# Scores of the attention layer from stacked queries and keys, made in another layer's banks

## The diff under test

Layer 2's normalised rows, query and key are now made in BX1 and BY1, behind layer 1; the query's parts lie in layer 1's hT1, the key's in wp1, both written out to DRAM. From there six DMAs for each head pair gather a stack of 96 partitions: (query high, high, low) beside (key high, low, high). Three stacks are in turn. A score block is then one matmul over 96 partitions. The context has its own tile, hTc. The order of all steps comes from a table of times (sorted; only the order is used) in place of the list scheduler. Semaphores for setup steps are merged.

```diff
-        pT1 = sb("pT1", [P, 2, C, N], F32R)
-        qp = sb("qp", [P, 2, C, N], F32R)
-        kp = sb("kp", [P, 2, C, N], F32R)
+        hTc = sb("hTc", [P, 2, C, N], F32R)
+        stacks = [sb(f"stacks{k}", [P, 2, 2, N], F32R) for k in range(QS)]
+        pT1, qp, kp = hT1, hT1, wp1
+        qk_dram = nc.dram_tensor("qk_dram", (2, 2, P, 2, C, N), F32).ap()
...
+        PERIOD = 55.940
+        AT = dict(
...
+            rows_T=(0, 67.300, 87.877, 112.047, 177.550, 185.316, 265.192),
...
+            attend=(0, 104.340, 218.852, 223.749, 232.253, 234.976, 255.898), x2=(0, 106.960), q_hi_part=(0, 116.286),
+            q=(0, 117.913), k=(0, 118.005), q_hi=(0, 118.042), k_hi=(0, 118.879), q_lo=(0, 118.976), k_lo=(0, 121.790),
+            v=(0, 122.005), q_out=(0, 122.855), k_out=(0, 123.340), stack=(0, 125.517, 127.253, 127.311, 132.973),
+            v_a=(0, 127.505), scores=(0, 128.249, 135.317, 148.956, 160.175), v_r=(0, 128.389),
...
+            when = sorted((t + PERIOD * u + SHIFTED.get(u, 0.0), u, name, k)
+                          for name, (first, *times) in AT.items()
+                          for k, t in enumerate(times, first) if t is not None for u in range(B))
+            return [(name, k, u) for _, u, name, k in when]
...
         def rows_bank(t):
-            return (BX1, BX1, BA, BB, BX, BJ)[t]
+            return (BX1, BX1, BX1, BB, BX, BJ)[t]
...
+                def query_out(_, u):
+                    sp.wait_ge(q_lo, u + 1)
+                    if u >= 2:
+                        sp.wait_ge(s_done, (u - 1) * (HQ // 2))
+                    sp.dma_start(qk_dram[u % 2, 0], f(qp[:])).then_inc(q_stored, 16)
...
+                def stack(p, u):
+                    n = of(u, p, HQ // 2) - 1
+                    sp.wait_ge(q_stored, 16 * (u + 1))
+                    sp.wait_ge(k_stored, 16 * (u + 1))
+                    if n >= QS:
+                        sp.wait_ge(s_done, n - QS + 1)
+                    oc, r = 2 * p // 4, 2 * p % 4
+                    for j, parts in enumerate(PARTS):
+                        for k, part in enumerate(parts):
+                            src = qk_dram[u % 2, k].rearrange("(r d) t c n -> d r t c n", d=DH)[:, r:r + 2, part, oc, :]
+                            sp.dma_start(f(stacks[n % QS][j * DH:j * DH + DH, k]), src).then_inc(stacked[n % QS], 16)
...
                 def high_of_rows(t, u):
                     act.wait_ge(rows_T[t], u + 1)
                     if t == 0 and u:
-                        act.wait_ge(wh_done(0), u)
+                        act.wait_ge(q_stored, 16 * u)
+                    if t == 2 and u:
+                        act.wait_ge(v_done, u)
...
                 def high_of_mj(_, u):
                     act.wait_ge(mj_done, u + 1)
+                    if u:
+                        act.wait_ge(k_stored, 16 * u)
...
-                        columns_from(BB, hT2, wq, low).then_inc(q_done, 1)
+                        columns_from(BY1, hT2, wq, low).then_inc(q_done, 1)
                 def key(_, u):
                     pe.wait_ge(rows_lo[2], u + 1)
-                    columns_from(BA, hT2, wk, None).then_inc(k_done, 1)
+                    columns_from(BX1, hT2, wk, None).then_inc(k_done, 1)
                 def scores(p, u):
...
-                    for c in range(C):
-                        for n, (a, b) in enumerate(PARTS):
-                            for h in (2 * p, 2 * p + 1):
-                                r, oc = slice(DH * (h % 4), DH * (h % 4) + DH), h // 4
-                                last = pe.matmul(bank(head_bank(h))[:, c, :], qp[r, a, oc, blk(c)], kp[r, b, oc, :],
-                                                 start=(n == 0), stop=(n == 2))
+                    pe.wait_ge(stacked[n % QS], 16 * 2 * len(PARTS) * (n // QS + 1))
+                    qk = stacks[n % QS][0:len(PARTS) * DH]
+                    for h in (2 * p, 2 * p + 1):
+                        for c in range(C):
+                            last = pe.matmul(bank(head_bank(h))[:, c, :], qk[:, 0, h % 2, blk(c)], qk[:, 1, h % 2, :],
+                                             start=True, stop=True)
```

More of the change, by code:

```diff
@@ L36, in adj_preln_kernel @@
     PARTS = ((0, 0), (0, 1), (1, 0))
-    XB, XI, PT = 4, 2, 2
+    XB, XI, PT, QS = 4, 2, 2, 3
     ctx = ExitStack()
@@ L224, in adj_preln_kernel @@
         split_lo = {False: sem("split_lo_scored"), True: sem("split_lo_plain")}
[L225 to L228, removed]
+        vstep, vsteps, ADJACENCY_STEPS = sem("vstep"), [0], 5
+        pool_step, POOLED = sem("pool_step"), 4
         wcol = sb("wcol", [P, HG + 1, C, 2])
@@ L239, in load @@
                     if NST - 5 <= n < NST:
-                        sp.wait_ge(adjacency_made, 1)
+                        sp.wait_ge(vstep, ADJACENCY_STEPS)
                     if n >= NST:
@@ L270, in _ @@
                 sp.wait_ge(small, 16 * 7)
-                sp.wait_ge(first_x, 16 * XI)
+                for u in range(XI):
+                    sp.wait_ge(loaded[u], 16)
             @block.gpsimd
             def _(pool):
[L275 to L278, removed]
+                pool.memset(ident[:], 0.0).then_inc(pool_step, 1)
+                pool.memset(pow_half[:], -0.5).then_inc(pool_step, 1)
+                pool.memset(v3[:], 1.0).then_inc(pool_step, 1)
+                pool.wait_ge(pool_step, POOLED - 1)
                 pool.affine_select(out=ident[:], in_=ident[:], compare_op=ALU.not_equal, fill=1.0, base=0,
-                                   pattern=[[-1, P]], channel_multiplier=1).then_inc(pooled, 1)
+                                   pattern=[[-1, P]], channel_multiplier=1).then_inc(pool_step, 1)
                 for n, (_, dst, g) in enumerate(units):
@@ L306, in _ @@
             def _(dve):
-                step = 0
                 def chain(ins):
[L311 to L314, removed]
+                    vsteps[0] += 1
+                    ins.then_inc(vstep, 1)
+                    dve.wait_ge(vstep, vsteps[0])
                 dve.wait_ge(adj_in, 32)
@@ L369, in _ @@
                     chain(dve.tensor_scalar(bo_nan[:, c, :], bo_nan[:, 0, :], zz[0][:, c:c + 1], None, ALU.mult))
[L371 to L383, removed]
@@ L423, in elu_of @@
[L423 to L452, removed]
@@ L454, in layer_2 @@
[L454 to L473, removed]
-                a("s_exp", h, SC, 0.8, ("smin", h), ("p_T", h - 2))
-                a("p_T", h, TE, 0.44, ("s_exp", h))
-                a("pT16_hi", h, SC, 0.5, ("p_T", h), ("values", h - 2))
-                a("pT16_lo", h, VE, 0.6, ("pT16_hi", h))
-                a("values", h, TE, 0.37, ("pT16_lo", h), ("v_c", 0), ("gather", h // 2 - 1) if h % 2 == 0 else ("values", h - 1))
-                if h % 2:
-                    a("gather", h // 2, VE, 0.6, ("values", h), ("normal", h // 2 - 1))
-                    a("normal", h // 2, PO, 0.5, ("gather", h // 2))
-            transposed(a, TR_CTX, ("normal", HQ // 2 - 1))
-            product(a, "wo", 0, (("rows_hi", TR_CTX),), (("rows_lo", TR_CTX),))
-            a("x3", 0, VE, 0.6, ("wo", 0), ("x_bo", 0))
@@ L528, in arrange @@
-        def arrange():
-            batches = []
-            for u in range(B):
-                names = {}
-                def a(name, k, engine, cost, *after):
-                    names[name, k] = dict(step=(name, k, u), engine=engine, cost=cost + ISSUE[engine], rest=0.0, ready=0.0, then=[],
-                                          after=[p for p in after if p] + [(name, k - 1), ago(name, k)])
-                for layer in (layers_0_1, layer_2, layer_3, ffn):
-                    layer(a)
-                batches.append(names)
-            todo = [st for names in batches for st in names.values()]
-            for u, names in enumerate(batches):
-                for st in names.values():
-                    before = [names[p] for p in st["after"] if len(p) == 2 and p in names]
-                    before += [batches[u - p[2]][p[:2]] for p in st["after"] if len(p) == 3 and u >= p[2]]
-                    st["missing"] = len(before)
-                    for p in before:
-                        p["then"].append(st)
-            def hop(p, st):
-                return 0.0 if p["step"][0] == st["step"][0] else HOP[p["engine"]][st["engine"]]
-            missing = {st["step"]: st["missing"] for st in todo}
-            line = [st for st in todo if not st["missing"]]
-            for st in line:
-                for n in st["then"]:
-                    missing[n["step"]] -= 1
-                    if not missing[n["step"]]:
-                        line.append(n)
-            assert len(line) == len(todo)
-            for st in reversed(line):
-                st["rest"] = st["cost"] + max([n["rest"] + hop(st, n) for n in st["then"]], default=0.0)
-            for st in todo:
-                st["rest"] += LEAD[section(*st["step"][:2])] + OWN_LEAD.get(st["step"][0].removesuffix("_hi_part"), 0)
-            free, order = [0.0] * 5, []
```

(153 more changed lines are left out.)

77 lines of the change are left out of this document (5 added, 72 removed).

## The computation

```python
# layer 0: deg * (h @ Wi.T + b) + adj @ (h @ Wj.T)
# layer 1: masked one-head graph attention
# layer 2, 8 heads of 32:
q = split_heads(h @ Wq.T + bq); k = split_heads(h @ Wk.T + bk); v = split_heads(h @ Wv.T + bv)
scores = einsum('bhqd,bhkd->bhqk', q, k) / sqrt(32)
scores = where(adj == 0, -inf, scores)
out = einsum('bhqk,bhkd->bhqd', softmax(scores), v)
out = merge_heads(out) @ Wo.T + bo
# layer 3: 4 graph-attention heads of 256, an output head, a feed-forward pair, a layernorm
```

## Where the time went without the edit

| what | value |
|---|---|
| time, median of 3 | 1848.74 us (1847.44 to 1849.46) |
| span of the profiled execution | 1846.0 us |
| TensorE busy | 1733.4 us (94%) |
| VectorE busy | 1600.9 us (87%) |
| ScalarE busy | 1559.0 us (84%) |
| GpSimd busy | 864.7 us (47%) |
| score matmuls (L1167) | 1536, 124.7 us busy |

### Its profile

The page is one execution under the profiler, slowest core; times in us unless marked ns, Lnnn a source line. Parts: engine busy times, 40 slices in busy tenths (PEclk is TensorE's granted clock), DMA queues, the critical chain, the costliest instruction groups (busy, mean ns, idle before and its releaser), DMA issues. The chain is left out here.

```text
span 1846.0 us, 45892 instructions
## 1 busy us (share of the span) xinstructions
PE 1733.4 (94%) x15880; PEld 1654.1 (90%) x15880; DVE 1600.9 (87%) x5359; ACT 1559.0 (84%) x3634; POOL 864.7 (47%) x1492
## 2 busy tenths in 40 slices
PE   0689999999999999999999999999999999999984
PEld 0678999999999999999999999999999999998874
DVE  6478999999999999999999999999999999988763
ACT  2368999888999988889998888999988889998873
POOL 4224444455544444555445455544445554444442
PEclk8699999999999999999999999999999999999998
DMA  5000000000000000000000000000000000000000
GB/s 168 12 18 8 19 24 19 24 25 24 13 24 19 19 24 25 24 13 24 19 20 23 25 24 16 21 19 25 19 25 24 25 13 25 19 13 19 19 18 12
DMA packets 31206, 43.83 MB, mean 24 GB/s; under 512 B 3328, under 2 KB 26880, under 8 KB 30976
## 3 DMA queue, kind: packets, MB, share of 16 engines
q1 hardware_dynamic: 30976, 40.91, 7.1%
HBM read 32.38 MB, written 8.52 MB: 22 GB/s over the span
## 5 line engine op out<-in xcount | busy, mean ns | idle before, releaser
L782 POOL TENSOR_TENSOR cx<-cx,rden 128x64 f32<-128x64 f32 x256 | 69.8, 294 | 510.9 <-DVE cx L1433 510.9
L926 ACT ACTIVATE pb<-lg,hmin 128x256 f32<-128x256 f32 x512 | 227.3, 500 | 41.2 <-DVE hmin L1415 36.4
L973 PE MATMUL ps<-wout,hid 128*128 128x256 f32 x1536 | 226.6, 290 | 1.2 <-DVE fu L1441 0.9
L752 POOL TENSOR_SCALAR ea<-ea,rs 128x256 f32<-128x256 f32 x256 | 127.5, 510 | 209.8 <-DVE rs L1371 209.4
L973 PE MATMUL ps<-pT,whs 128*128 128x256 f32 x1536 | 210.5, 287 | 0.0
L973 PE MATMUL ps<-wh,hT 128*128 128x256 f32 x1536 | 204.6, 286 | 0.2 <-DVE whs L1331 0.2
L1415 DVE CUSTOM_DVE_ANT_0 lg<-ps,maskp 128x256 f32<-128x256 f32 x512 | 190.5, 420 | 14.9 <-PE ps L1167 11.7
L973 PEld LDWEIGHTS ps<-wout,hid 128*128 128x128 f32 x1536 | 195.4, 190 | 5.5 <-issue 1.0
L1423 DVE TENSOR_TENSOR pT<-ps,pT 128x512 f16<-128x512 f32 x256 | 170.4, 687 | 29.0 <-ACT pT L934 25.2
L973 PEld LDWEIGHTS ps<-pT,whs 128*128 128x128 f32 x1536 | 193.0, 192 | 0.3 <-issue 0.2
L973 PEld LDWEIGHTS ps<-wh,hT 128*128 128x128 f32 x1536 | 189.6, 191 | 0.4 <-DVE whs L1331 0.4
(11 more groups left out here) (188 smaller groups left out, 4788.9 us busy)
## 6 DMA issues: line engine op xcount, KB each, us to landing
tbc<-t_dram SPq DMA_DIRECT2D x32, 512.0 KB, 3.8
xin<-x_in SPq DMA_DIRECT2D x32, 256.0 KB, 2.9
out<-xs SPq DMA_DIRECT2D x32, 256.0 KB, 2.2
t_dram<-st_rows SPq DMA_DIRECT2D x128, 1.0 KB
xs<-a_heads SPq DMA_DIRECT2D x4, 128.0 KB, 6.7
pT<-a_heads SPq DMA_DIRECT2D x4, 128.0 KB, 5.5
lg<-W_out SPq DMA_DIRECT2D x2, 256.0 KB, 5.6
tb<-adj SPq DMA_DIRECT2D x1, 256.0 KB, 2.8
```

The costliest lines, as they stand in the source:

```text
L752: last = pool.tensor_scalar(ea(g)[:, c, :], ea(g)[:, c, :], rs[g][:, c:c + 1], 1.0, ALU.mult, ALU.mult)
L926: last = act.activation(pb[h % 2][:, c, :], lg[h % 2][:, c, :], ACT.Exp, bias=hmin[h % 2][:, c:c + 1], scale=-1.0)
L973: last = pe.matmul(dst, lhs(a, t), rhs(b, t), start=(not low and opens and n == 1), stop=(low is not False and closes and n == terms * len ...
```

## Expected

The prediction took TensorE's work, plus fill and drain, to bound the kernel: 1849 - 49 saved + 22 charged (10 fill and drain, 12 waits) = 1822 us, between 1793 and 1865, with chance 0.70 of faster.

## Timing with the edit

The edit hardly moved the run time (-0.18%).

The changed kernel takes 1845.45 us (1840.63 to 1848.02, 14 runs) beside 1848.42 us of the kernel before: a ratio of 0.9982, 95% interval 0.9975 to 0.9989. That is 3 us faster, and within 0.2%. The profiled executions of both kernels span 1846.0 us, so their traces can be set against each other without scaling; that of the changed kernel took 1847.85 us, 2.4 us above its median.

A forecast was written before the change was run, and what follows sets the result against it.

The forecast's parts named there:

- The saving itself: Score matmuls on TensorE: four over 96 rows instead of twelve over 32, 0.52 us a pair instead of 0.90, saving 49 us.
- the charge for the rest: Added to the time: 10 us for a longer fill and drain, 12 us for waits the new order does not cover.
- The condition that the forecast set: All of the 49 us saving shortens the kernel if TensorE stays as full as now; doubted a little.
- the longer stay on layer 1's two banks: Layer 1's banks, held 47 us today, must also take layer 2's rows, query and key before the next batch enters.
- VectorE's load: VectorE keeps about 51.4 us of work in a period shortened by 1.5 us, rising from 92% to about 95% busy.
- The trip through DRAM: Query and key go out and back before the first scores: two hops, 6 to 7 us, mostly behind other matmuls.
- The strongest way to the other side: The longer two-bank chain, not TensorE's work, becomes the period: 1.0 us more a batch, 1881 us; chance of slower 0.23.

## Afterwards

### Why the prediction missed the gain

**The saving itself was right.** Four matmuls over 96 rows were expected to hold TensorE for 0.52 us a head pair instead of 0.90, 49 us in all. They hold it for 0.48 us, and TensorE's busy time fell by 48.7 us, from 1733.4 to 1684.7.

**The step that failed is the charge for the rest**: 10 us for a longer fill (the time until all stages run) and drain (the time after the last batch has entered), and 12 us for waits that the new order does not cover. Neither figure was worked out from rows, and both were about half of what was lost. Together they cost about 46 us, the 49 saved less the measured 3. The main cause of the outcome is that TensorE waited as much longer as it worked less, in two places: its idle time rose from 112.6 to 161.3 us, by 48.7. In the fill it lost some 21 us. In the 26 batches between the queries of batches 3 and 29 the saved matmuls, 1.52 us of busy time a batch, should have won 39.5 us, and 17.1 were won: some 22 us went to waits. So 1822 us was forecast, and 1845.45 measured, beside 1848.42 of the kernel before. The condition that the forecast set, TensorE as full as before, did not hold: in a middle stretch of 1384 us it idled for 38.2 us where it had idled for 6.4.

**The fill, 21 us of it.** The prediction named the longer stay on layer 1's two banks and feared it most for the period; it bit at the start. Before, the first layers of a batch could run while the batch before it was still short of its query: batch 2's sum over neighbours came at 112.52 us, batch 1's query at 123.33. Now they come behind query and key in the same banks: batch 1's query comes at 128.78 us, batch 2's sum at 152.41, and batch 3's query starts at 235.57 us, not 214.83. When every score matmul was issued twice, which gave TensorE its old work back, a batch in the middle took 53.49 us, beside 53.41 before the change, and batch 3's query came at 240.37 us: with the work given back the loss of time is in the fill. With the order changed in the fill alone, so that TensorE waited 0.68 us instead of 6.25 for the first stacks, the kernel took 1848.72 us, no less. With the list scheduler in place of the table, batch 3's query still came at 234.35 us. So neither the first wait for the stacks nor the table makes the fill long by itself. What remains is what these runs share, the new banks and the copies with the waits that they bring, or an order better than either; no run took the banks or the copies away, so which of them it is stays open. The 21 us are idle time of TensorE and not slower matmuls: up to batch 3's query it was busy for 147.2 us before and 146.5 after, at a mean granted clock of 0.90 and 0.89.

**The steady state.** A batch takes 52.43 us at best instead of 53.41, and 52.75 on average between the queries of batches 3 and 29. With its work cut, TensorE waits 0.79 us a batch for VectorE and 0.46 us for ScalarE, where it had hardly waited at all. With every score matmul issued twice, 61 us more of matmuls, the kernel took 25 us longer: only some 40% of what is added to TensorE at the scores shows in the time. The prediction had counted all of the saving but the 12 us charged to waits.

**What the longer wait was made of.** VectorE's load, at 93 to 95% as foreseen, was not it as such. (The prediction set the 51.4 us that VectorE works in a stretch of 56 us against one batch, which took 53.41 us; the share comes to some 94% either way.) In 30 of the 32 batches GpSimd's addition of the output bias, of 1.50 us, held one VectorE instruction for 1.52 us instead of 0.42, just ahead of the probabilities that TensorE waited for. With that addition and one GpSimd subtraction moved to other places, that wait was gone, VectorE still 93% busy, and the kernel took 1834.26 us, 0.9929 of the kernel before as against 0.9982. A batch then took 52.43 us on average instead of 52.75. So these holds cost some 10 us, most of it in the steady state. Moving the addition alone gave some 4 us, 0.9959 of the kernel before, as a smaller VectorE instruction was then held beside the subtraction. Holds as long had been there before the change as well (26 of the 256 minima, behind another GpSimd instruction), while TensorE's waits for VectorE in the middle stretch came to 0.7 us in all. The Trainium skill has this in "SBUF — State Buffer", under "Who interferes with whom": a VectorE instruction with two SBUF inputs contends with a GpSimd instruction that reads SBUF, and the one that came first keeps the ports to its end. The trace agrees: GpSimd's addition began 0.27 us ahead of the VectorE instruction, which took 1.52 in place of 0.42 us and ended 0.28 us after it.

**The trip through DRAM** was estimated at 6 to 7 us. From the end of the key's eviction to the landing of the first head pair's stack the trace has 6.9 to 9.3 us. In most batches that is just in time, within 1.7 us of the scores. In six of 28 batches the key's copy out takes 4.5 to 4.8 us in place of 2.6 (median), and TensorE waits 0.2 to 0.7 us for the first stack; those batches take 53.1 to 53.7 us, together some 5 us above the shortest period. That link is read from the trace; no run took the late copies away. With some 8 us for the holds in these 26 batches, some 9 of the 22 us are left, by estimate, whose cause stays open.

**The strongest way to the other side**, that the longer chain on the two banks becomes the period (1881 us), did not happen: the period stayed below the old one.

### What to carry to other kernels

Work taken from the engine that is always busy is won only down to the next limit. Where two others are nearly as full, as VectorE with 94% and ScalarE with 90% of the middle stretch here, reckon with waits between engines in every period, and read what stands on VectorE's and GpSimd's timelines just ahead of each. A move that lengthens the stay of one item on a shared buffer may leave the period shorter, as here by 0.66 us a batch, and still lengthen the fill, here by 20.7 us; write the entry times of the first items down separately. A gain from a pipeline's body and a loss at its ends can cancel to nothing in the median, and only entry times and idle time side by side show it.

### What the runs showed of the hardware

A VectorE instruction of 128x2 elements on two SBUF inputs, 0.16 us alone, took 1.23 us beside a GpSimd subtraction of 128x512 that had begun 0.07 us earlier; how small the VectorE instruction is did not help it.

Three products stacked on 96 rows took TensorE 0.12 us a matmul, twelve matmuls over 32 rows for two heads in turn 0.075 us each. A third as many matmuls therefore saved 0.42 us of 0.90, not two thirds.

With the copies through DRAM, the loads of x took 4.2 us to land at the median, where the kernel before had 2.9.
